# Softmax sums inverted inside the global attention stage, and its closing stage rebuilt without the inversion

### What is the reference?

```python
    def _L0_attn_ref(x, qkv_w, qkv_b, proj_w, proj_b):
        ...
        scale = 1.0 / jnp.sqrt(jnp.asarray(HD, dtype=x.dtype))
        scores = jnp.einsum('bhqe,bhke->bhqk', q, k) * scale
        attn = jax.nn.softmax(scores, axis=-1)
        out = jnp.einsum('bhqk,bhke->bhqe', attn, v)
        out = jnp.transpose(out, (0, 2, 1, 3)).reshape(b, s, d)
        out = jnp.einsum('bsd,ed->bse', out, proj_w) + proj_b
        return out
    ...
    x = L0_attn_x
    x = _layernorm(x + _L0_attn_ref(x, L0_attn_qkv_w, L0_attn_qkv_b, L0_attn_proj_w, L0_attn_proj_b), axis=-1)
    x = _layernorm(x + _L0_ffn_ref(x, ...), axis=-1)
    x = _layernorm(x + _L1_attn_ref(x, ...), axis=-1)
    x = _layernorm(x + _L1_ffn_ref(x, ...), axis=-1)
    return x
```

### What does the change do?

In the core stage the row of sums of each head is moved, SBUF to SBUF, from one partition with 512 elements to 32 partitions with 16, so that all four heads fill a tile of 128 x 16; VectorE inverts that tile, and the reciprocals go to HBM in place of the sums. The inversion stands in VectorE's order at unit 10 for the second half of the block before and at unit 28 for the first half. The prologue computes 12 units of block 1 instead of 16, the shift is transposed after turn 13 instead of 11, and SyncE stores the first half before it moves the shift rows. In the closing stage the reciprocals are loaded, VectorE divides straight from PSUM, and ScalarE does the last scaling; the copy of the shares and the inversion are gone.

```diff
-    HALF = UNITS // 2
-    TURN_SHIFT_AT = 11
+    HALF = 20
+    TURN_SHIFT_AT = 13
     SHIFT_POS = 4 * TURN_SHIFT_AT + 4
     COPY_AT = (1, 9)
+    INVERT_AT = (5, 14)
...
         if n < HALF:
-            return (t + 1, k + p, 1 - p, HALF + n) if not (isinstance(t, int) and t + 1 >= NI) else None
+            return (t + 1, k + p, 1 - p, UNITS - HALF + n) if not (isinstance(t, int) and t + 1 >= NI) else None
...
                 for h in range(4):
+                    sp.dma_start(total[qc][32 * h:32 * h + 32], o_sb[qc][32 * h + EA:32 * h + EA + 1]
+                                 .rearrange("j (r f) -> j r f", f=EA)).then_inc(gathered[qc], 16)
+                for h in range(4):
                     sp.dma_start(feats[EA * h:EA * (h + 1)], o_sb[qc][32 * h:32 * h + EA]).then_inc(stored[qc], 16)
-                    sp.dma_start(sums_out.rearrange("b h n -> (b h) n")[bass.ds(t * 4 + h, 1), qc * CH:(qc + 1) * CH],
-                                 o_sb[qc][32 * h + EA:32 * h + EA + 1]).then_inc(stored[qc], 16)
+
+            def store_recip(t, k, qc):
+                sp.wait_ge(recip_done, t * 2 + qc + 1)
+                sp.sem_inc(passed, 1)
+                sp.dma_start(recips_out.rearrange("b g q r f -> (b g) q r f")[bass.ds(t, 1), qc]
+                             .rearrange("x r f -> (x r) f"), recip[qc][:]).then_inc(recip_out[qc], 16)
...
                 if not (static and t == 0):
                     store(t - 1, k, 1)
+                    store_recip(t - 1, k, 1)
+                store(t, k, 0)
                 if not (static and t + 1 >= NI):
                     shift_rows(t + 1, k + p, 1 - p)
-                store(t, k, 0)
+                store_recip(t, k, 0)
...
-            for u in range(HALF):
+            for u in range(UNITS - HALF):
                 row_scores(1, 0, 1, u)
...
+            def invert(t, qc):
+                ve.wait_ge(gathered[qc], t * 64 + 64)
+                if not (isinstance(t, int) and t == 0):
+                    ve.wait_ge(recip_out[qc], t * 16)
+                ve.reciprocal(recip[qc][:], total[qc][:]).then_inc(recip_done, 1)
...
+                    if n == 2 * INVERT_AT[0] and not first:
+                        invert(t - 1, 1)
+                    if n == 2 * INVERT_AT[1]:
+                        invert(t, 0)
...
 def attn_close
...
-                sp.dma_start(total[p][:], sums[k, :, p * CH:(p + 1) * CH]).then_inc(h_in[p], 16)
+                for g in range(QUADS):
+                    sp.dma_start(recip[p][4 * g:4 * g + 4], recips[k, g, p].rearrange("(h r) f -> h (r f)", h=4)
+                                 ).then_inc(h_in[p], 16)
...
-                    act.copy(share[p][:, c], share_ps[p][c][:]).then_inc(share_done, 1)
-
-            pipelined(act, NC, [(copy_share, 0)])
+            def norm(t, k, p):
+                act.wait_ge(offset_done, t + 1)
+                act.wait_ge(stored[p], k * 16 + 16)
+                for a in range(TPC):
+                    act.activation(out[p][:, a], res[p][:, a], ACT.Identity, bias=offset[p][:, a:a + 1],
+                                   scale=rstd[p][:, a:a + 1]).then_inc(normed, 1)
+
+            pipelined(act, NC, [(norm, 2)])
...
-            pipelined(pool, NC, [(divide, 0), (add_bias, 0), (root, 1)])
+            pipelined(pool, NC, [(add_bias, 0), (root, 1)])
...
-                ve.reciprocal(recip[p][:], total[p][:]).then_inc(recip_done, 1)
+            def divide(t, k, p):
+                ve.wait_ge(h_in[p], k * 80 + 80)
+                ve.wait_ge(y_mm, t * 2 + 2)
+                for c in range(DC):
+                    ve.wait_ge(share_mm, t * DC + c + 1 + 2 * DC)
+                    ve.tensor_tensor(hT[p][:, c], h[p][:, c], share_ps[p][c][:], ALU.mult).then_inc(hT_done, 1)
...
-                for a in range(TPC):
-                    ve.tensor_scalar(out[p][:, a], res[p][:, a], mv[p][:, a, 0:1], rstd[p][:, a:a + 1],
-                                     ALU.subtract, ALU.mult).then_inc(normed, 1)
-
-            pipelined(ve, NC, [(invert, 0), (add, 1), (moments, 1), (norm, 2)])
+                ve.scalar_tensor_tensor(offset[p][:], mv[p][:, :, 0], -1.0, rstd[p][:], ALU.mult, ALU.mult
+                                        ).then_inc(offset_done, 1)
+
+            pipelined(ve, NC, [(divide, 0), (add, 1), (moments, 1), (offsets, 2)])
```

More of the change, by code:

```diff
@@ L233, in _, with attn_core @@
             pipelined(dve_, NC, [(rest_parts, 0), (value, 0)])
-def attn_core(nc, parts, values, ident, heads_out, sums_out):
+def attn_core(nc, parts, values, ident, heads_out, recips_out):
     UNITS = 4 * KT
@@ L288, in attn_core @@
         o_sb = [st.sb(f"o_sb{i}", [P, CH]) for i in range(2)]
+        total = [st.sb(f"total{i}", [P, EA]) for i in range(2)]
+        recip = [st.sb(f"recip{i}", [P, EA]) for i in range(2)]
         row_ps = [st.ps(f"row_ps{i}", [P, 2, CH]) for i in range(2)]
@@ L308, in attn_core @@
         stored = [st.sem(f"stored{i}") for i in range(2)]
+        gathered = [st.sem(f"gathered{i}") for i in range(2)]
+        recip_done = st.sem("recip_done")
+        recip_out = [st.sem(f"recip_out{i}") for i in range(2)]
         passed = st.sem("passed")
@@ L369, in _ @@
             store(NI - 1, 0, 1)
+            store_recip(NI - 1, 0, 1)
             for qc in range(2):
-                sp.wait_ge(stored[qc], 128 * NI + 128)
+                sp.wait_ge(stored[qc], 64 * NI + 64)
+                sp.wait_ge(recip_out[qc], 16 * NI)
         @blk.tensor
@@ L477, in _ @@
                 pool.memset(k2[p][ROWS:K2], 1.0).then_inc(ones_set, 1)
-                pool.sem_inc(stored[p], 128)
+                pool.sem_inc(stored[p], 64)
         @blk.vector
@@ L512, in copy_o @@
                 ve.wait_ge(v_mm, t * TURNS + (qc + 1) * KT + V_CREDIT)
-                ve.wait_ge(stored[qc], t * 128 + 128)
+                ve.wait_ge(stored[qc], t * 64 + 64)
+                if not (isinstance(t, int) and t == 0):
+                    ve.wait_ge(gathered[qc], t * 64)
                 ve.tensor_copy(o_sb[qc][:], o_ps[:]).then_inc(o_read, 1)
+            def invert(t, qc):
+                ve.wait_ge(gathered[qc], t * 64 + 64)
+                if not (isinstance(t, int) and t == 0):
+                    ve.wait_ge(recip_out[qc], t * 16)
+                ve.reciprocal(recip[qc][:], total[qc][:]).then_inc(recip_done, 1)
             def body(t, k, p):
@@ L538, in _, with attn_close @@
             copy_o(NI - 1, 1)
+            invert(NI - 1, 1)
 EPS = 1e-5
-def attn_close(nc, x, heads, sums, proj_wT, proj_b_row, ident, x1):
+def attn_close(nc, x, heads, recips, proj_wT, proj_b_row, ident, x1):
     with Stage(nc, "cl") as st:
@@ L553, in attn_close @@
         h = [st.sb(f"h{i}", [P, DC, CH]) for i in range(2)]
-        total = [st.sb(f"total{i}", [HA, CH]) for i in range(2)]
         recip = [st.sb(f"recip{i}", [HA, CH]) for i in range(2)]
-        share = [st.sb(f"share{i}", [P, DC, CH]) for i in range(2)]
         xr = [st.sb(f"xr{i}", [P, TPC, D]) for i in range(2)]
@@ L565, in attn_close @@
         rstd = [st.sb(f"rstd{i}", [P, TPC]) for i in range(2)]
+        offset = [st.sb(f"offset{i}", [P, TPC]) for i in range(2)]
         share_ps = [[st.ps(f"share_ps{i}{c}", [P, CH]) for c in range(DC)] for i in range(2)]
@@ L573, in attn_close @@
         spread_done = st.sem("spread_done")
-        recip_done = st.sem("recip_done")
         share_mm = st.sem("share_mm")
-        share_done = st.sem("share_done")
         hT_done = st.sem("hT_done")
@@ L582, in attn_close @@
         rstd_done = st.sem("rstd_done")
+        offset_done = st.sem("offset_done")
         normed = st.sem("normed")
@@ L598, in load @@
             def load(t, k, p):
-                sp.wait_ge(recip_done, t + 1)
                 sp.wait_ge(hT_done, t * DC + DC)
+                sp.wait_ge(share_mm, t * DC + DC)
                 sp.sem_inc(passed, 1)
-                sp.dma_start(total[p][:], sums[k, :, p * CH:(p + 1) * CH]).then_inc(h_in[p], 16)
+                for g in range(QUADS):
+                    sp.dma_start(recip[p][4 * g:4 * g + 4], recips[k, g, p].rearrange("(h r) f -> h (r f)", h=4)
+                                 ).then_inc(h_in[p], 16)
                 sp.dma_start(h[p][:], heads[k].rearrange("(c r) n -> r c n", r=P)[:, :, p * CH:(p + 1) * CH]
@@ L622, in _ @@
             pe.sem_inc(y_mm, 4)
+            pe.sem_inc(share_mm, 2 * DC)
             pe.wait_ge(const_in, 48)
@@ L626, in share_out @@
             def share_out(t, k, p):
-                pe.wait_ge(recip_done, t + 3)
+                pe.wait_ge(h_in[p], k * 80 + 80)
                 for c in range(DC):
-                    pe.wait_ge(share_done, t * DC + c + 1)
+                    pe.wait_ge(hT_done, t * DC + c + 1)
                     pe.matmul(share_ps[p][c][:], spread[:, 8 * c:8 * c + 8].rearrange("h x e -> h (x e)"),
@@ L646, in _ @@
         def _(act):
[L647 to L652, removed]
```

(25 more changed lines are left out.)

### What does the profiler show before the change?

The page is one execution under the profiler, slowest core; times in us unless marked ns, Lnnn a source line. Parts: engine busy times, 40 slices in busy tenths (PEclk is TensorE's granted clock), DMA queues, the critical chain, the costliest instruction groups (busy, mean ns, idle before and its releaser), DMA issues. The chain is left out here.

```text
span 6521.5 us, 122596 instructions
## 1 busy us (share of the span) xinstructions
PE 5833.2 (89%) x33868; PEld 3321.9 (51%) x33868; DVE 4089.2 (63%) x9905; ACT 2995.0 (46%) x6773; POOL 1822.1 (28%) x1778
## 2 busy tenths in 40 slices
PE   8799999999954999998999799999899898888677
PEld 4222222222222566666555466666455465666566
DVE  6788888888634666665222466666333233888787
ACT  2177777777710566665111366666211122222266
POOL 2100000000023566665111366666221100222155
PEclk9799999999966999999999899999899998999888
DMA  7656555565423000001111101001212155323332
GB/s 226 144 80 89 76 88 82 81 89 74 65 81 104 26 30 29 29 29 52 52 48 35 43 29 31 29 29 31 84 55 63 43 184 186 83 83 83 89 97 81
DMA packets 517552, 477.87 MB, mean 73 GB/s; under 512 B 65308, under 2 KB 435792, under 8 KB 515408
## 3 DMA queue, kind: packets, MB, share of 16 engines
q1 hardware_dynamic: 517456, 476.74, 31.1%
HBM read 315.74 MB, written 160.01 MB: 73 GB/s over the span
## 5 line engine op out<-in xcount | busy, mean ns | idle before, releaser
L491 DVE TENSOR_REDUCE co_neg_max<-co_row_ps 128x1 f32<-128x1024 f32 x1024 | 1217.0, 1220 | 265.9 <-PE co_row_ps L387 262.7
L460 ACT ACTIVATE co_probs<-co_col_ps 128x512 f32<-128x512 f32 x2048 | 1117.6, 597 | 420.4 <-PE co_col_ps L404 394.0
L404 PE MATMUL co_col_ps<-co_q,co_k 99*128 99x512 bf16 x2048 | 706.7, 382 | 9.4 <-ACT co_probs L460 6.6
L387 PE MATMUL co_row_ps<-co_k,co_q 96*128 96x512 bf16 x2048 | 632.7, 391 | 33.5 <-DMA co_k<-qk_parts 26.7
L1067 POOL TENSOR_TENSOR wa_probs<-wa_probs,wa_recip 128x512 f32<-128x512 f32 x512 | 522.2, 1041 | 465.9 <-DVE wa_recip L1108 465.9
L1096 DVE CUSTOM_DVE_ANT_0 wa_sim<-wa_s_ps,wa_mask 128x256 f32<-128x256 f32 x1024 | 376.7, 415 | 403.0 <-PE wa_s_ps L927 383.1
L988 ACT ACTIVATE wa_probs<-wa_sim,wa_low 128x256 f32<-128x256 f32 x1024 | 510.9, 501 | 193.3 <-DVE wa_low L1096 193.3
L413 PE MATMUL co_o_ps<-co_probs,co_v 128*32 128x512 f32 x4096 | 545.7, 605 | 57.6 <-DVE co_o_sb L514 54.2
L404 PEld LDWEIGHTS co_col_ps<-co_q,co_k 99*128 99x128 bf16 x2048 | 195.3, 96 | 656.5 <-ACT co_probs L460 431.3
L1341 ACT ACTIVATE gf_ge<-gf_g_ps,gf_bias 128x512 f32<-128x512 f32 x192 | 131.8, 687 | 824.3 <-PE gf_g_ps L1315 824.3
L896 PE MATMUL wa_qk_ps<-wa_w,wa_hT 128*128 128x512 f32 x1024 | 483.5, 616 | 1.0 <-ACT wa_hT L977 1.0
(11 more groups left out here) (216 smaller groups left out, 10086.8 us busy)
## 6 DMA issues: line engine op xcount, KB each, us to landing
co_q<-qk_parts SPq DMA_DIRECT2D x384, 128.0 KB, 8.7
co_k<-qk_parts SPq DMA_DIRECT2D x384, 128.0 KB, 11.3
qk_parts<-pj_split SPq DMA_DIRECT2D x96, 256.0 KB, 2.8
rec<-tp_recs SPq DMA_DIRECT2D x16, 1028.0 KB, 7.0
ts_rc<-rec SPq DMA_DIRECT2D x64, 257.0 KB, 2.7
values<-pj_v SPq DMA_DIRECT2D x64, 256.0 KB, 3.6
co_v<-values SPq DMA_DIRECT2D x32, 512.0 KB, 13.6
wa_xr<-x SPq DMA_DIRECT2D x128, 128.0 KB, 2.0
```

The source lines that it names most:

```text
L387: mm = pe.matmul(row_ps[u % 2][:, half], q1[p][0:ROWS, h, qt * P:(qt + 1) * P], k1[p][0:ROWS, h, half * CH:(half + 1) * CH], start=True, s ...
L404: pe.matmul(col_ps[pos % 3][:], k2[p][0:K2, h, kt * P:(kt + 1) * P], q2[p][0:K2, h, qc * CH:(qc + 1) * CH], start=True, stop=True).then_in ...
L460: act.activation(probs[m % 4][:, h], col_ps[place(m, h) % 3][:], ACT.Exp, scale=float(EA) ** -0.5).then_inc(col_read, 1)
L491: ve.tensor_reduce(neg_max[p][:, u:u + 1], row_ps[u % 2][:].rearrange("r a n -> r (a n)"), AXX, ALU.max, negate=True).then_inc(maxed, 1)
```

### How fast was the old version?

| | us |
|---|---|
| median of 3 runs | 6516.86 (6516.32 to 6517.52) |
| the profiled execution, its own time | 6523.31 |
| its span in the trace | 6521.5 |
| TensorE busy in the span | 5833.2 (89%) |
| VectorE busy | 4089.2 (63%) |
| ScalarE busy | 2995.0 (46%) |
| 64 copies of the product out of PSUM (L514), first and last start | 324.4 and 1818.7 |

### What did the forecast say?

The prediction took TensorE and VectorE together to hold the core stage, and a chain no engine fills to set the closing stage. Its terms, -109 - 5 + 165 + 20 = +71 us, gave 6588 us, range 6450 to 6665.

### Faster or slower?

Slower: a run takes 3.2% more time than it did.

The changed kernel took 6723.36 us, median of 4 runs (6713.44 to 6731.06), against 6517.19 us (6516.32 to 6520.02): a ratio of 1.0315, 95% interval 1.0297 to 1.0333. It is 206 us slower, where 71 us were forecast, and lies above the range.

A forecast was written before the change was run, and what follows sets the result against it.

The forecast's parts named there:

- 109 us gained in the closing stage: Closing stage: 16 chunks fall from 17.1 to an estimated 10.3 us each, 16 x 6.8, minus 109 us.
- 5 in the prologue: Prologue: four row maxima less, minus 5 us.
- 165 lost to a wait in 30 core blocks: Core stage, row maximum 10: gather queued behind both loads; VectorE stands 6.5 us, TensorE about 5.5, 30 blocks, plus 165 us.
- 20 to a slower clock: TensorE may come back at a lower clock, as it runs in the closing stage; plus 20 us.
- one queue serves in order: Core-stage DMA: the gather issued behind both loads waits for them and lands near 1036.5 us.
- The rival to the forecast: Core stage: gather passes loads or they drain sooner, VectorE never stands; closing gain remains, near 6405 us; faster given 0.26.

### Why was the prediction wrong?

The forecast was 71 us slower: 109 us gained in the closing stage, 5 in the prologue, 165 lost to a wait in 30 core blocks, 20 to a slower clock. The direction and the mechanism were right; the loss in the core blocks was mis-sized, 185 us against 288, and that took the time out of the range.

**The main cause.** VectorE reaches the inversion of the previous block's second half before row maximum 10, while the gather, the move of the sums that feeds it, lies in the one DMA queue behind 3.5 MB of loads. VectorE stood (sat idle) 239.5 us there in all and TensorE 208.2 us behind it, 30 times. With the inversion eight maxima later, nothing else changed, the kernel took 6423.45 us instead of 6723.36; with the inversion left in place and only the gather moved ahead of the second load it took 6423.07 us. So the wait and what follows it cost 300 us, and without them the change is 1.4% faster than before (6516.4 us beside those runs). That one queue serves in order was read from the kernel before, and it held: 2 KB took 11.5 us to land behind the loads, 1.7 us at the median over the kernel. The Trainium skill, DMA: Bandwidth & Descriptors, section Queues, rings and completion order, says that each DMA engine consumes the descriptors of a ring in order; these landings agree.

**The length of the wait.** The forecast had VectorE stand 6.5 us and TensorE 5.5 in each of 30 blocks, 165 us; they stood 8.0 and 6.9 us on average, and TensorE 208 us in all. I had the loads begin 2 us later than before; in one block they began 5.8 us ahead of its copy of the product (1022.9 against 1028.7), where before it was 8.3 us (1009.3 against 1017.6), which is 2.5 us. And I let the gather land 25 us after the loads begin; in 28 blocks of the kernel after, the inversion followed the first load by 26.1 us on average, and by 22.7 to 28.1 us in single blocks.

**The clock.** This was the worst term: 20 us forecast, 80 measured. For the same matmuls TensorE's busy time between the first and the last copy grew from 1427.3 to 1507.6 us. Both terms together, 208 + 80, are the 288 us that the core blocks lost. Around one stand the granted clock reads 1.00 ahead of it, 0.53 in the 6 us behind it (nearly all of them at the lower level, 1.2 GHz) and 1.00 after that, and it fell to the lower level at all 30 stands; the product with v takes 1.94 us instead of 1.07. The trace of before did show it, in the closing stage, where TensorE stands 7.5 us a chunk on average and the clock reads 0.59 and 0.70 in two stretches of 50 us (1900 to 2000 us); I named it and priced it at under 1 us a block, when one product's extra 0.9 us alone is more. The Trainium skill, TensorE: Matmul & The Clock Gate, section Part 1, says that an idle array falls back to half rate and runs at full rate again only after it has been busy; the windows agree.

**How the loss scales.** With the inversion only four maxima later, the kernel took 6538.48 us. Against the kernel without the wait, its core blocks lost 104.5 us: 43.7 in slower matmuls (1472.3 against 1428.6 us busy), the other 60.8 idle. That is 1.5 us of clock and 2.0 us of standing per block, against 2.6 and 6.9 in the changed kernel: on average, a stand three times shorter still cost more than half of the clock. The average hides two cases: the clock fell behind 20 of TensorE's 28 stands, at some 2.2 us each, and behind 8 it did not. The length of the stand alone does not tell them apart, since the clock fell behind one of 1.74 us (0.53 in the 3.6 us after it) and stayed at 1.00 behind one of 2.86 us; what does was not tested.

**The closing stage.** Forecast -109 us, measured -93.5 (302.4 to 208.9 us). I had put a chunk at 10.3 us; stores that are two chunks apart are 21.7 us apart (2181.24 and 2202.95), 10.9 us a chunk. I had taken 9.7 us of products on TensorE as the floor, from durations at the lower clock; they took 7.5 us a chunk (119.8 us in 16), and TensorE waits for the rest: share products stand for the load of `cl_h`, 58.5 us over the stage. That the loop through store and load sets the chunk is read from the trace, not tested. In the chunk below SyncE issued the load of `cl_h` at 2184.16, behind the store of 2181.24, and the products began at 2188.61. SyncE's and TensorE's timelines of the closing stage, kernel after:

```profile
2181.24 0.40 SPq L642 DMA_DIRECT2D x<-cl_out  x1
...
2184.16 0.40 SPq L633 DMA_DIRECT2D cl_h<-heads  x1
...
2202.95 0.40 SPq L642 DMA_DIRECT2D x<-cl_out  x1
```

```profile
2188.61 3.77 PE L661 MATMUL cl_share_ps<-cl_recip,cl_spread 16*128 16x512 f32 x4 [7.08 <-DMA cl_h<-heads]
2192.31 5.37 PE L670 MATMUL cl_y<-cl_w,cl_hT 128*128 128x256 f32 x16
2197.61 1.98 PE L661 MATMUL cl_share_ps<-cl_recip,cl_spread 16*128 16x512 f32 x4
```

The clock shows here too: the share products take 3.77 us behind the stand and 1.98 us in the chunk after.

**The prologue and the reordering.** Forecast -5 us; the first copy came 9.6 us earlier, of which VectorE's four maxima less are about 5 (4 x 1.22 us). Another 3.9 us lie ahead of the core stage's first matmul (237.64 us before, 233.75 after), which the change does not touch: that start moves by some us from trace to trace (232.75 and 231.35 in two other kernels with the same stage ahead). The lead of 12 row tiles and the later shift are all but free: with the wait gone, the core blocks took 1495.4 us against 1494.3 before. With the old lead and shift put back alone and the wait in place, the kernel took 6701.62 us, 22 of the 206 us less, so they are not the cause. Why the queue needs 22.7 us in one block and 28.1 in another was not tested.

**The rival to the forecast** (no wait, 6405 us) was not what happened, but it is close to what the change is worth once its gather is placed well: 6423 us.

### What carries over to other kernels?

Price an in-order wait on a DMA by everything queued ahead of that DMA, not by its own size, and look for the slot in the consumer's order that comes after that; here moving either the issue or the consumer by a few instructions turned 3.2% slower into 1.4% faster. Where the waiting engine holds up TensorE, add the matmuls that run at half clock afterwards, from rows: here 2.6 us on top of stands of 6.9 us, and 1.5 us on average on top of 2.0 us. A short stand can cost the clock or not, so give it a range.

### What was unexpected of the hardware?

A stand of TensorE of only 2.8 us was followed by about 3 us at the lower clock: the granted clock still read 1.00 in the 2.9 us of the stand and 0.51 in the 3.2 us after it. In the same kernel one of 1.74 us was followed by the lower clock and one of 2.86 us was not. A 2 KB transfer took 11.5 us to land behind 3.5 MB, and the issue of four such transfers took SyncE 4.3 us there, against 2.4 us when the queue was empty.
